# Filling the logit operands of two attention layers with rows of zeros, and reordering the steps of four images

**Trace summary.** How to read it: one execution, slowest core, us unless ns; L and a number is a source line. 1 busy time by engine, 2 the same in 40 slices (tenths; PEclk the granted TensorE clock), 3 DMA queues, 4 the chain that set the end, 5 groups by cost and what they waited for, 6 DMA issues and landing times.

```text
span 336.3 us, 6367 instructions
## 1 busy us (share of the span) xinstructions
PE 304.7 (91%) x2460; PEld 241.2 (72%) x2460; DVE 180.4 (54%) x439; ACT 143.1 (43%) x257; POOL 50.5 (15%) x107
## 2 busy tenths in 40 slices
PE   0799899799999999998789897889899999999996
PEld 0578577566877888776676775557677896889996
DVE  4703086534268745558278866697754633432033
ACT  2455505022434654555614453524476217551330
POOL 2517451000030102014022201001023001120000
PEclk9999999855599999999999998799799999999999
DMA  7947752930210000003600558230550000000002
GB/s 263 177 136 235 260 160 59 344 99 24 68 43 3 1 2 2 1 2 104 180 3 0 140 142 247 67 87 0 140 146 2 0 4 1 2 2 0 2 15 80
DMA packets 19707, 27.27 MB, mean 81 GB/s; under 512 B 3368, under 2 KB 15896, under 8 KB 19422
## 3 DMA queue, kind: packets, MB, share of 16 engines
q1 hardware_dynamic: 17278, 23.33, 24.2%
q10 hardware_dynamic: 1568, 2.84, 2.4%
q0 software_dynamic: 832, 0.70, 0.8%
HBM read 15.55 MB, written 8.21 MB: 71 GB/s over the span
## 4 chain that ended last, share of the span: by engine, by line
PE 78%; ACT 8%; DMA 7%; issue 3%; DVE 1%; SPq 1%; ACTq 0%; POOL 0%; DVEq 0%; POOLq 0%
PE big L780 12%; PE one L625 7%; PE big L789 7%; PE big L654 7%; PE big L588 6%; PE big L602 4%; PE big L771 4%; PE big L667 3%; PE big L586 3%; DMA area<-area 3%; PE one L643 3%; PE big L600 3%; PE big L848 2%; PE big L687 2%; ACT probs L925 2%
## 5 line engine op out<-in xcount | busy, mean ns | idle before, releaser
L1086 DVE TENSOR_REDUCE top<-big 98x4 f32<-98x784 f32 (+1 forms) x48 | 50.4, 1092 | 22.2 <-PE big L602 12.6
L925 ACT ACTIVATE probs<-big 98x784 f32<-98x784 f32 (+1 forms) x48 | 42.4, 924 | 45.0 <-PE big L588 29.8
L780 PE MATMUL big<-area,par 128*128 128x256 f32 x192 | 43.7, 381 | 0.4 <-ACT area L946 0.3
L780 PEld LDWEIGHTS big<-area,par 128*128 128x128 f32 x192 | 35.7, 190 | 5.8 <-issue 1.2
L1200 POOL TENSOR_TENSOR var<-mv,eps 128x2 f32<-128x2 f32 x20 | 3.9, 195 | 212.9 <-DVE mv L998 212.9
L789 PE MATMUL big<-par,area 128*128 128x192 f32 x192 | 33.2, 329 | 1.5 <-ACT area L946 1.1
L789 PEld LDWEIGHTS big<-par,area 128*128 128x128 f32 x192 | 31.1, 189 | 2.8 <-issue 2.5
L1154 DVE TENSOR_TENSOR x<-big,x 128x384 f32<-128x384 f32 x20 | 11.1, 555 | 36.8 <-PE big L789 22.3
L625 PE MATMUL one<-probs,v 98*32 98x196 f32 (+1 forms) x384 | 26.9, 405 | 2.3 <-DMA area<-area 2.3
L946 ACT ACTIVATE area<-big,par 128x256 f32<-128x256 f32 x48 | 18.7, 479 | 13.1 <-PE big L780 13.0
L654 PE MATMUL big<-area,par 128*128 128x256 f32 x96 | 23.7, 400 | 0.7 <-ACT area L866 0.7
(11 more groups left out here) (122 smaller groups left out, 465.0 us busy)
## 6 DMA issues: line engine op xcount, KB each, us to landing
rel_scratch<-area ACTq DMA_DIRECT2D x4, 660.0 KB, 4.0
qs<-q_parts SPq DMA_DIRECT2D x4, 576.0 KB, 4.7
ks<-k_main SPq DMA_DIRECT2D x4, 384.0 KB, 5.6
par<-packed SPq DMA_DIRECT2D x1, 1440.0 KB, 6.1
q_side<-rel_turned SPq DMA_DIRECT2D x16, 84.0 KB
par<-packed SPq DMA_DIRECT2D x1, 1154.0 KB, 8.6
k_side<-table SPq DMA_DIRECT2D x6, 192.0 KB
q_parts<-qk_part SPq DMA_DIRECT2D x4, 288.0 KB, 2.8
```

The lines of the kernel that those rows point to most:

```text
L780: last = mm(tile(uses[0])[:, m % 4 * N:(m % 4 + 1) * N], w_fc1_all[k][:, kt, m * P:(m + 1) * P], xt_all[u][:, kt, :], start=kt == 0, stop= ...
L925: nc.scalar.activation(probs[nth % 2][0:rows, kt, :, 0:cols], tile(uses[0])[0:rows, :].rearrange("p (j n) -> p j n", j=GH)[:, :, 0:cols], ...
L1086: vec.tensor_reduce(into, src, AX.X, ALU.max, negate=True).then_inc(taken[uses[0][0]], 1)
```

**Timings so far.**

| what | us |
|---|---|
| three runs | 335.47, 332.2, 337.36 (median 335.47) |
| the profiled execution, time | 338.15 |
| its span | 336.3 |
| busy: TensorE, VectorE, ScalarE, GpSimd | 304.7, 180.4, 143.1, 50.5 |
| mean granted TensorE clock | 0.944 |

**Reference program.**

```python
# layer 0: windows of 14 x 14 tokens (padded), relative positions
qkv = win @ w_qkv + b_qkv
attn = jnp.einsum('bqd,bkd->bqk', q * scale, k)
rel_h = jnp.einsum('bhwc,hkc->bhwk', rq, Rh)
rel_w = jnp.einsum('bhwc,wkc->bhwk', rq, Rw)
attn = attn + rel_h[..., None] + rel_w[:, :, :, None, :]
attn = jax.nn.softmax(attn.reshape(-1, WS * WS, WS * WS), axis=-1)
x = shortcut + (attn @ v) @ w_proj + b_proj
x = x + gelu(layer_norm(x) @ w_fc1 + b_fc1) @ w_fc2 + b_fc2
# layer 1: a small adapter
x = x + (hid * sigmoid(1.702 * hid)) @ W2 + b2      # hid = layer_norm(x) @ W1 + b1
# layer 2: attention over all 256 tokens of an image
dots = jnp.einsum('bhid,bhjd->bhij', q, k) * scale
h = x + (softmax(dots) @ v) @ proj_w + proj_b
x = h + gelu(layer_norm(h) @ lin1_w + lin1_b) @ lin2_w + lin2_b
# layer 3: rfft2, two small complex products by blocks of 24 channels, soft shrink, irfft2, plus x
```

**Change tried.**

- The layer 0 operands get 64 rows instead of 48: the row of maxima moves to row 63, and the rows between are zeros in one operand. The turned logits of "top" use 63 rows instead of 47.
- The layer 2 operands get 128 rows instead of 99, and 125 instead of 96 in "top". Row 125 and the two behind it hold the maxima, the rows between are zeros.
- The fixed rows of layer 0 lie repeated for six heads in DRAM, and are no longer repeated by the transfer. Those of the first buffer are loaded at the start, those of the others at the first two `rel_load` steps; each buffer has a semaphore of its own. The fixed rows of layer 2 are loaded after the last `rel_load`.
- The weights of layers 0 and 2 are issued at later steps, in smaller pieces, those of layer 2 after a wait on a projection.
- `INTERLEAVE` is new.

```diff
-S_ROWS = QK_ROWS + PARTS
+TOP_PARTS_AT = P - PARTS
...
-TOP_AT = MASK_AT + 3
-L_ROWS = TOP_AT + 1
 SIDE, NS = 64, NH // 2
+TOP_AT = SIDE - 1
...
-    (None, [("w_qkv1", 2 * 3 * C), ("b_proj1", C), ("w_fc1_1", 2 * F)]),
-    (None, [("b_fc2_1", C), ("w_fc2_1", FM * C), ("fw2", FP * 2 * FC), ("fb1", FP), ("fb2", 3 * C)]),
+    (None, [("w_qkv1", 2 * 3 * C), ("b_proj1", C)]),
+    (None, [("w_fc1_1", 2 * F), ("fw2", FP * 2 * FC)]),
+    (None, [("b_fc2_1", C), ("w_fc2_1", FM * C), ("fb1", FP), ("fb2", 3 * C)]),
...
-L0_SEGMENTS, L2_SEGMENTS, OVER_REL, OVER_L0 = (2, 3), (4, 5), 6, 7
+L0_SEGMENTS, L2_SEGMENTS, OVER_REL, OVER_L0 = (2, 3), (4, 5, 6), 7, 8
...
-    "ababaacdcdabAabcdaaabcbdabBacaadaaacabbdaaaaaabbbbbdababaacabaaCcabbabbbbcDaaccdbbbabcccbadbbccabddbcdbb"
-    "dacccccbcddadbbacccccadbcacddacdcdaccabcdbccadbcddcdddbbddaaddbcaaddcbdbccaddcaaacbbacdadbababbaaaadabbd"
-    "bacdadabccbbbdccbccadcabdcbbbadbdaccbccbcbcabbcacabcdddccbdbcddcadbcdcdadddddddaddbcdadbdcdcdbcddcdcdcda"
-    "dbcd"
+    "aaaaAbcbacabdcadbbBbacabcccdaaaaaaabaCbdcaaaaaacbbbbdbbaabaaccbadaacbabbadbbbcaDadcbbbadcbcabddbbabddbcd"
+    "bbacccacbcadbbcdabcdccbccaccdacdddcbaddccbadddcadaabdbcdddcdbccddbcdbabacdaccabdcaaddbbacaaadcbbbaabdaac"
+    "baaddacabbbdacbcaccbccdacbbddbbaccbbccbccbacbbdccacabdddcbcdbcddbdaccddadddddddaddbcdadbddccdbcddcdcdcdb"
+    "dcad"
...
-            for r in range(REL_RING):
+            def fixed_rows(r):
+
                 for side in range(2):
                     at = side * SIDE
-                    sp.dma_start(k_ring[r][at + REL_AT:at + L_ROWS, :, :], b_over(table[0:L_ROWS - REL_AT, :], NS))\
-                      .then_inc(sides_ready, 16)
-                    sp.dma_start(q_ring[r][at + MASK_AT:at + TOP_AT, :, :], b_over(table[L_ROWS - REL_AT:, :], NS))\
-                      .then_inc(sides_ready, 16)
+                    sp.dma_start(k_ring[r][at + REL_AT:at + SIDE, :, :], table[0:SIDE - REL_AT, :, :])\
+                      .then_inc(sides_ready[r], 16)
+                    sp.dma_start(q_ring[r][at + MASK_AT:at + TOP_AT, :, :], table[SIDE - REL_AT:, :, :])\
+                      .then_inc(sides_ready[r], 16)
+
+            fixed_rows(0)
             sp.dma_start(con[:, :], consts).then_inc(const_loaded, 16)
-            for r in range(ATT_RING):
-                sp.dma_start(ks_ring[r][QK_ROWS:S_ROWS, :, :].rearrange("p h n -> p (h n)"), rows).then_inc(const_loaded, 16)
...
-                if (stage, NTH.get((stage, k, u))) == ("rel_load", 0):
-                    for segment in L0_SEGMENTS:
-                        load(segment)
-                if (stage, NTH.get((stage, k, u))) == ("rel_rows", 1):
-                    for segment in L2_SEGMENTS:
-                        load(segment)
+                if stage == "rel_rows" and 0 < NTH[stage, k, u] < 3:
+                    load(L0_SEGMENTS[NTH[stage, k, u] - 1])
+                if stage == "rel_load" and NTH[stage, k, u] + 1 < REL_RING:
+                    fixed_rows(NTH[stage, k, u] + 1)
+                if (stage, k) == ("proj", 0) and NTH[stage, k, u] < len(L2_SEGMENTS):
+                    sp.wait_ge(*filled(uses[0]))
+                    load(L2_SEGMENTS[NTH[stage, k, u]])
...
+                    for r in range(ATT_RING):
+                        sp.dma_start(ks_ring[r][QK_ROWS:P, :, :].rearrange("p h n -> p (h n)"), rows).then_inc(tops_ready, 16)
+                        sp.dma_start(qs_ring[r][QK_ROWS:TOP_PARTS_AT, :], rows[0:TOP_PARTS_AT - QK_ROWS, :]).then_inc(tops_ready, 16)
...
-                    return mm(out[:, 0:N], ks(u)[0:S_ROWS, h, kt * P:(kt + 1) * P], qs(u)[0:S_ROWS, h * N:(h + 1) * N],
+                    return mm(out[:, 0:N], ks(u)[:, h, kt * P:(kt + 1) * P], qs(u)[:, h * N:(h + 1) * N],
                               start=True, stop=True)
-                return mm(out[0:WH, 0:WN], side_of(k_side(u), h, L_ROWS, slice(kt * WH, (kt + 1) * WH)),
-                          side_of(q_side(u), h, L_ROWS, slice(0, WN)), start=True, stop=True)
+                return mm(out[0:WH, 0:WN], side_of(k_side(u), h, SIDE, slice(kt * WH, (kt + 1) * WH)),
+                          side_of(q_side(u), h, SIDE, slice(0, WN)), start=True, stop=True)
...
-                    return mm(out[:, 0:N], qs(u)[0:QK_ROWS, h * N:(h + 1) * N][:, tile_ * P:(tile_ + 1) * P],
-                              ks(u)[0:QK_ROWS, h, :], start=True, stop=True)
+                    return mm(out[:, 0:N], qs(u)[0:TOP_PARTS_AT, h * N:(h + 1) * N][:, tile_ * P:(tile_ + 1) * P],
+                              ks(u)[0:TOP_PARTS_AT, h, :], start=True, stop=True)
...
-                        pe.wait_ge(sides_ready, 16 * SIDE_LOADS)
+                        pe.wait_ge(sides_ready[OPERANDS.index(u) % REL_RING], 16 * 4)
                         pe.wait_ge(sides_loaded[u], 16 * 6)
                         pe.wait_ge(qr_loaded[u], 16 * 4)
                     if (k, n) == (1, 0):
+                        pe.wait_ge(tops_ready, 16 * 2 * ATT_RING)
...
-    table = np.zeros((L_ROWS - REL_AT + 3, N), np.float32)
+    table = np.zeros((SIDE - REL_AT + TOP_AT - MASK_AT, N), np.float32)
...
-    table[L_ROWS - REL_AT:] = windows() == np.arange(1, 4)[:, None]
+    table[SIDE - REL_AT:SIDE - REL_AT + 3] = windows() == np.arange(1, 4)[:, None]
...
-    rows = np.ones((PARTS, NH * N), np.float32)
+    rows = np.zeros((P - QK_ROWS, NH * N), np.float32)
+    rows[TOP_PARTS_AT - QK_ROWS:] = 1.0
...
-              "rows": rows.astype(ml_dtypes.bfloat16), "table": side_table()}
+              "rows": rows.astype(ml_dtypes.bfloat16), "table": np.repeat(side_table()[:, None], NS, 1)}
```

More of the change, by code:

```diff
@@ L352, in program @@
         sides_loaded = [sem(f"sides_loaded{u}") for u in range(B)]
-        sides_ready = sem("sides_ready")
+        sides_ready = [sem(f"sides_ready{r}") for r in range(REL_RING)]
+        tops_ready = sem("tops_ready")
         rel_written = [sem(f"rel_written{u}") for u in range(B)]
@@ L447, in b_over @@
             return ap.unsqueeze(1).broadcast_to([ap.shape[0], n, ap.shape[1]])
-        SIDE_LOADS = 4 * REL_RING
         def gather(eng, u, axis, landed):
@@ L585, in logits @@
                 if layer == 1:
-                    return mm(out[:, 0:N], ks(u)[0:S_ROWS, h, kt * P:(kt + 1) * P], qs(u)[0:S_ROWS, h * N:(h + 1) * N],
+                    return mm(out[:, 0:N], ks(u)[:, h, kt * P:(kt + 1) * P], qs(u)[:, h * N:(h + 1) * N],
                               start=True, stop=True)
-                return mm(out[0:WH, 0:WN], side_of(k_side(u), h, L_ROWS, slice(kt * WH, (kt + 1) * WH)),
-                          side_of(q_side(u), h, L_ROWS, slice(0, WN)), start=True, stop=True)
+                return mm(out[0:WH, 0:WN], side_of(k_side(u), h, SIDE, slice(kt * WH, (kt + 1) * WH)),
+                          side_of(q_side(u), h, SIDE, slice(0, WN)), start=True, stop=True)
             def small_logits(out, u, h):
                 small = slice(WN, N)
-                return mm(out[0:SMALL, 0:SMALL], side_of(k_side(u), h, L_ROWS, small),
-                          side_of(q_side(u), h, L_ROWS, small), start=True, stop=True)
+                return mm(out[0:SMALL, 0:SMALL], side_of(k_side(u), h, SIDE, small),
+                          side_of(q_side(u), h, SIDE, small), start=True, stop=True)
             def queries(out, u, layer, h, tile_):
                 if layer == 1:
-                    return mm(out[:, 0:N], qs(u)[0:QK_ROWS, h * N:(h + 1) * N][:, tile_ * P:(tile_ + 1) * P],
-                              ks(u)[0:QK_ROWS, h, :], start=True, stop=True)
+                    return mm(out[:, 0:N], qs(u)[0:TOP_PARTS_AT, h * N:(h + 1) * N][:, tile_ * P:(tile_ + 1) * P],
+                              ks(u)[0:TOP_PARTS_AT, h, :], start=True, stop=True)
                 return mm(out[0:WH, 0:WN], side_of(q_side(u), h, TOP_AT, slice(tile_ * WH, (tile_ + 1) * WH)),
@@ L715, in _ @@
                     else:
-                        pe.wait_ge(const_loaded, 16 * (1 + ATT_RING))
+                        pe.wait_ge(const_loaded, 16)
                         pe.wait_ge(top_step, (TOPS.index(u) + 1) * 4)
@@ L908, in _ @@
                     for p in range(PARTS * k):
-                        row = QK_ROWS + p
+                        row = TOP_PARTS_AT + p
                         act.dma_start(qs(u)[row:row + 1, :].rearrange("o (h n) -> o h n", h=NH),
@@ L1223, in _ @@
                 if (stage, k, u) == ("ln", LN_L0M, 0):
-                    have(pool, "ad_b1", "fw2")
+                    have(pool, "ad_b1")
                     gp.tensor_scalar(hid_nb[:, :], p_("ad_b1", HID), -1.702, None, ALU.mult).then_inc(setup_late, 1)
+                if (stage, k, u) == ("ln", LN_L2A, 0):
+                    have(pool, "fw2")
                     pool.wait_ge(rstd_ready, NTH["stats", k, u] + 1)
```

**Effect.** The kernel now needs 2.4% more time.

| | us |
|---|---|
| changed kernel, four runs | 341.75, 340.66, 342.44, 341.86 (median 341.81) |
| kernel before, beside it and earlier | median 336.42 (332.2 to 337.74) |
| ratio, after to before | 1.0235, interval 1.0138 to 1.0332 |
| span of the profiled execution | 339.9 |
| mean granted clock | 0.965 (0.944 before) |

The change made the kernel slower by about 2%, where a gain of about 3% was forecast. The same kernel comes out with different amounts of half clock from execution to execution (the kernel before took 329.2 to 341.2 us in one set of seven runs, with mean clocks from 0.94 to 0.978), so medians stand with their ranges, and ratios to the kernel before leave the disturbed runs out.

A forecast was written before the change was run, and what follows sets the result against it. TensorE was taken to bound the kernel; 335.5 - 9 (clock) - 2 (start loads and order) + 1 (larger fixed rows) was given as 323.5 us, put at 325 for a possible shorter dip, between 314 and 336.

The forecast's parts named there:

- TensorE's busy time bounds the run: Whole kernel: TensorE busy 304.7 of 336.3 us, VectorE next at 180.4; only 31.6 us idle and slow-clock stretches can shrink.
- A matmul of 64 rows takes as long as one of 48: Logit matmuls: duration at a given clock stays, 326 ns at full clock and 531 ns in the slow stretch.
- Rows of zeros keep the clock at 2.4 GHz: 65 to 90 us: fuller operands and fewer gaps before it turn 25 us at half clock into 12.5; 9 us counted.
- Larger fixed rows, 1 us: 20 to 110 us, where loads already crowd: more than a megabyte of extra transfers costs 1 us.
- Loads taken from the start and the new order, 2 us: Loads leave the full 5 to 15 us stretch, and the order may close some of 22.9 us idle: 2 us gained.
- The sum: Whole kernel: 335.5 - 9 - 2 + 1, given as 323.5 us.
- one more dip of the clock: Place not named: some shorter dip may open elsewhere, so 325 us was said instead of 323.5.
- If it fails: Clock falls anyway from the idle gap, not the row count; crowded queue delays first logits by 3 us: 338 us.

**Why the prediction was wrong.**

The prediction said 325 us, faster than 336.4; the changed kernel took 341.8. The main cause is the load of 19 fixed rows of zeros and windows, 6,144 bytes each, of which each of the three operand buffers takes two. One transfer engine of 16 carries it, and the transfers behind it wait. With nothing changed but that these loads are cut into 16 and 3 rows (and those of 29 rows in layer 2 into 16 and 13), the same kernel took 330.75 us: the cause is worth 11.1 us. It turns a gain of 5.7 us (336.42 to 330.75) into a loss of 5.4. The two cuts were not timed apart, but 11.6 us of lead stand already at 73 us, where SyncE comes to the fixed rows of layer 2.

How the medians add up from 336.42 us: the new order alone +3.8 (340.19); fixed rows and weights loaded later, with the fixed rows repeated in DRAM, -14.7 (325.47); rows of zeros in loads cut in two +5.3 (330.75); the loads of 19 and 29 rows left whole +11.1 (341.8). The first and the third step join medians whose ranges overlap and are up to 12 us wide; the second and the last are clear of them. Another sequence would give other shares: with the old order the same cut was worth 20.1 us.

Point by point:

- TensorE's busy time bounds the run. It does, but the loss came by its idle time, which rose from 31.6 to 42.0 us. Busy time fell to 297.9.
- A matmul of 64 rows takes as long as one of 48. Right: 326 ns at full clock in both kernels.
- Rows of zeros keep the clock at 2.4 GHz, worth 9 us. This held in part. The zeros alone, in the kernel before, brought TensorE's busy time from 304.7 to 292.2 us and a mean clock of 0.979 to 0.985 in four of four runs (0.938 to 0.978 without), and still took 334.8 us. Under the new order they gained nothing that shows: without zeros, three of five executions had mean clocks of 0.979 to 0.984, and with zeros and cut loads the four had 0.972 to 0.982. Nor do they keep the clock through every gap. With zeros alone it stayed at 1.00 after 5 us in which TensorE was busy for 3.32; in the changed kernel, after 3.48 of 5 us, it fell for 3.4 us. Without zeros it fell after 3.42 of 5 us and stayed down for 27 us. In the traces the half clock without zeros has stretches of 17 to 27 us, and with zeros of 10 at most. That the zeros cause this is likely from the traces and not proved, as the kernels also differ in timing.
- Larger fixed rows, 1 us. This is the step that failed. They were priced as bytes on all 16 engines. The page counts 1.9 MB more (29.16 against 27.27), but the shape cost most: at 60 to 66 us the transfer share was 0.07, 1.1 engines of 16, at 26 GB/s. In the middle of the run the relative rows of the first image were queued behind such loads. Of their 112 packets, 104 started by 43.7 us and the last eight only from 52.6 us on, and TensorE waited 9.2 us for them, from 46.5 to 55.7 us. The same queue held SyncE for 8.89 us in five gathers that take 4.05 us with the cut loads, and the first gathers began at 27.0 and not 22.1 us. What was put at 1 us is thus 11.1 us for the shape, and 5.3 us by the medians for the zeros in cut loads, clock gain included. The Trainium skill, page "DMA: Bandwidth & Descriptors", section "Why a DMA increments its semaphore by 16 and not by 1", states that a transfer is spread over the largest number of engines up to 16 that divides the slowest dimension of both its sides. By that rule 19 and 29 rows get one engine and 16 rows get 16. The trace agrees: the share was 0.07 for the loads of 19 rows, and 0.07 and 0.06 from 90 to 100 us, when those of 29 rows were under way.
- Loads taken from the start and the new order, 2 us. Too small, and two effects in one: the later loads with the repeated table are worth 14.7 us under the new order, the new order alone costs 3.8. Together they are worth 10.9 us, five times the term.
- The sum. 335.5 - 9 - 2 + 1 is 325.5 us and not 323.5. The forecast of 325 us, meant to leave room for one more dip of the clock, left none.
- If it fails, the gap makes the clock fall anyway and the crowded queue delays the first logits by 3 us: 338 us. The second half named the right place at a third of its size, and another reason: at 46 to 50 us, within the wait, the transfer engines were busy for a share of 0.09 and not crowded. New gaps did cost clock too: after 1.62 us of work in 30 to 35 us it stood at 0.50 for the next 5 us, with zeros in the operands.

The rival, that the new order starves TensorE while the first image's transfers run, fell as the main cause: with the old order put back and the loads left whole the kernel took 352.4 us, 10.6 more. A part of the wait is the order's: with the new order alone, in the kernel before, it was 3.6 us.

**What to carry to other kernels.**

Before a load is priced by its bytes, look at its number of rows: 19 rows, a prime number, went to one transfer engine, and whatever was queued behind them, however small, waited for that engine. Its sign in a profile is a transfer share near 1/16 while a wait for a transfer lasts (0.09 here), or while loads are under way at all (0.07). Cutting off a piece of 16 rows costs one more issue; rounding the rows up to a multiple of 16 would be another way, which was not tried. Rows of zeros that fill a matmul's contraction took no time on TensorE and may save some of its clock, but they have to be loaded, and where and in what shape decides whether anything is left of the gain: here the changed kernel without them, at 325.5 us, was the fastest by the median.

**What the runs showed of the hardware.**

- One transfer engine carried rows of 6,144 bytes at 26 GB/s, and held up transfers spread over more engines than its own: of 112 relative rows, issued by 41.5 us, 104 started by 43.7 us and eight from 52.6 us on, and TensorE could start at 55.7 us.
- A blocked queue reaches back to the issuing engine: one issue of a gather by SyncE, 0.65 to 0.9 us in most cases, took 4.44 us; with the cut loads the longest took 1.11 us.
- TensorE's granted clock fell to 0.50, the 1.2 GHz level, after stretches of 5 us with 3.42 us of work (kernel before), 3.14 (changed kernel without zeros) and 3.48 (changed kernel), and stayed at 1.00 after one with 3.32 (zeros alone). In the changed kernel it was back after 3.4 us. In the kernel before, with operands of 47 and 48 rows in part of the work, it stayed down for 27 us, of which TensorE was busy for 26.99.
